# Unpacking 4-bit weights on VectorE: nibbles joined with themselves shifted, in place of separate sizes and signs

**Profile.** How to read it: one execution, slowest core, us unless ns; L and a number is a source line. 1 busy time by engine, 2 the same in 40 slices (tenths; PEclk the granted TensorE clock), 3 DMA queues, 4 the chain that set the end, 5 groups by cost and what they waited for, 6 DMA issues and landing times.

```text
span 933.0 us, 14160 instructions
## 1 busy us (share of the span) xinstructions
PE 858.7 (92%) x4994; PEld 498.8 (53%) x4994; DVE 623.2 (67%) x1246; ACT 593.4 (64%) x964; POOL 640.9 (69%) x645
## 2 busy tenths in 40 slices
PE   2999677779999999999999999999999999999995
PEld 1888444445555555555555555555555555544442
DVE  7789899877666767677766767677677766511102
ACT  3335366776777776666766767676667666686653
POOL 6766544588888788878888888878887887121112
PEclk9999898999999999999999999999999999999998
DMA  5214010343433333433433432323443320000001
GB/s 162 64 49 112 23 35 14 79 82 82 92 75 79 82 67 89 80 88 89 93 91 92 92 71 80 74 70 86 91 89 90 90 70 12 12 12 11 12 12 56
DMA packets 80117, 64.14 MB, mean 69 GB/s; under 512 B 51312, under 2 KB 61168, under 8 KB 79920
## 3 DMA queue, kind: packets, MB, share of 16 engines
q1 hardware_dynamic: 79040, 61.06, 28.1%
q10 hardware_dynamic: 1008, 2.20, 0.8%
HBM read 54.71 MB, written 8.53 MB: 68 GB/s over the span
## 4 chain that ended last, share of the span: by engine, by line
PE 71%; DVE 12%; ACT 7%; POOL 4%; issue 4%; DMA 1%; ACTq 0%; POOLq 0%; DVEq 0%
PE conv L544 18%; PE gate_up L565 12%; PE gate_up L567 12%; PE y_sum L603 6%; PE y_sum L602 6%; PE y_sum L601 6%; ACT pair_hi L695 3%; ACT gate_up L727 3%; PE y_sum L521 2%; PE turn_a L490 2%; POOL pair L826 2%; DVE z L983 2%; DVE o_cols L1002 2%; PE turn_b L490 1%; PE gate_up L544 1%
## 5 line engine op out<-in xcount | busy, mean ns | idle before, releaser
L727 ACT ACTIVATE gate_up<-gate_up,step_scale 128x512 f32<-128x512 f32 x528 | 343.0, 661 | 197.3 <-PE gate_up L567 195.2
L565 PE MATMUL gate_up<-xn_cols,w_gu 128*128 128x512 f16 x704 | 269.1, 382 | 13.9 <-ACT gate_up L727 10.6
L567 PE MATMUL gate_up<-xn_cols,w_gu 128*128 128x512 f16 x704 | 268.4, 381 | 0.0
L544 PE MATMUL conv<-pair_hi,t_in 128*128 128x288 f16 x1184 | 243.9, 290 | 24.5 <-DVE z L991 16.7
L544 PEld LDWEIGHTS conv<-pair_hi,t_in 128*128 128x128 f16 x1184 | 115.7, 99 | 109.3 <-DVE z L991 23.1
L1002 DVE TENSOR_REDUCE o_cols<-z 128x128 f32<-128x1280 f32 x112 | 166.4, 1485 | 3.1 <-issue 0.3
L852 POOL TENSOR_TENSOR pair_lo<-pair,pair_hi 128x1152 f16<-128x1152 f32 x64 | 152.5, 2395 | 12.0 <-ACT pair_hi L695 11.8
L826 POOL TENSOR_TENSOR pair<-c_cols 128x1024 f32<-128x1024 f32 x64 | 144.6, 2260 | 17.7 <-ACT c_cols L679 14.6
L1035 DVE SCALAR_TENSOR_TENSOR silu_g<-gate_up,step_scale,silu_g 128x512 f32<-128x512 f32 x88 | 65.8, 748 | 136.0 <-PE gate_up L567 136.0
L983 DVE TENSOR_TENSOR z<-conv,q_cols 128x512 f32<-128x512 f32 x120 | 82.5, 688 | 79.7 <-PE conv L544 79.1
L544 PE MATMUL conv<-pair_lo,t_in 128*128 128x288 f16 x592 | 122.8, 290 | 0.0
(11 more groups left out here) (163 smaller groups left out, 1256.9 us busy)
## 6 DMA issues: line engine op xcount, KB each, us to landing
c_cols<-ctx_columns SPq DMA_DIRECT2D x24, 384.0 KB, 4.4
q_cols<-x_columns SPq DMA_DIRECT2D x24, 384.0 KB, 5.5
c_in<-ctx SPq DMA_DIRECT2D x64, 128.0 KB
t_in<-toeplitz_taps SPq DMA_DIRECT2D x32, 256.0 KB, 5.6
out<-x SPq DMA_DIRECT2D x64, 128.0 KB
x_in<-x SPq DMA_DIRECT2D x62, 128.0 KB
col_factors<-factor_rows SPq DMA_DIRECT2D x12, 192.0 KB, 4.9
more_factors<-factor_rows SPq DMA_DIRECT2D x12, 192.0 KB, 4.7
```

Source lines behind the costliest of these rows:

```text
L544: mm = pe.matmul(conv_home(head, n)[:, half, 0:PAIRS], w, m[:, head % 2, 2 * b + half, :], start=(b == 0 and part == 0 and m is pair_hi), ...
L565: pe.matmul(bank, w, xn_cols[:, g % 2, 0, k, :], start=(k == 0), stop=False, skip_group_check=(k > 0))
L567: mm = pe.matmul(bank, w, xn_cols[:, g % 2, 1, k, :], start=False, stop=True, skip_group_check=(k > 0))
L727: act.activation(bank, bank, ACT.Copy, scale=step_scale[:, k, up * IC + u:up * IC + u + 1]).then_inc(step_scaled, 1)
```

**Old kernel.**

- median of 3 runs: 933.81 us (933.42 to 934.65)
- profiled execution, its own time: 934.84 us
- its span: 933.0 us
- PE busy: 858.7 us (92%)
- DVE busy: 623.2 us (67%)
- ACT busy: 593.4 us (64%)
- POOL busy: 640.9 us (69%)
- chain that ended last: PE 71%, DVE 12%, ACT 7%, POOL 4%, issue 4%

**Task.**

```python
def _dequant_fp4(packed_i32, scales_f16, group_size):
    w = packed_i32.astype(jnp.uint32)
    nib = w[:, :, None] >> (jnp.arange(8) * 4) & 15
    # LUT: 0, 0.5, 1, 1.5, 2, 3, 4, 6 and the same with a minus sign for nibbles 8 to 15
    vals = _FP4_LUT[nib].reshape(out_f, in_p * 8)
    return vals * repeat(scales_f16.T, group_size, axis=1)

x = x + tanh(g_xattn) * attention(ctx_2048, ctx_2048, layernorm(x))   # causal convolution of products of channels
gate_up = einsum('bsh,oh->bso', layernorm(x), w_gu)                   # w_gu: (2816, 512), from 4 bits
h = silu(gate_up[..., :I]) * gate_up[..., I:]                         # I = 1408
y = einsum('bsi,hi->bsh', h, w_down)                                  # w_down: (512, 1408), from 4 bits
x = x + tanh(g_ffn) * y / sqrt(mean(y * y) + 1e-6)
```

**Modification.**

`gate_bits` no longer shifts the upper 64 partitions of the packed words in place and no longer makes a size and a sign. It masks whole nibbles (with a shift by four on partitions 64 to 127, without one on partitions 0 to 63), and one `scalar_tensor_tensor` joins the nibbles with themselves shifted left by three: bit 3, the sign, then also stands at bit 6. The extra copies of bits are dropped by the mask 0x8E008E00 that follows as before. `down_bits` does the same for the low and the high nibbles. Four VectorE instructions of a gate batch become three, six of a down batch become four.

```diff
             def down_bits(batch):
...
                 words = packed_dn[:, batch * n:(batch + 1) * n]
+                dve.tensor_scalar(dn_nibbles[0][:, 0:n], words, 0x0F0F0F0F, None, ALU.bitwise_and).then_inc(bits_done, 1)
+                dve.tensor_scalar(dn_nibbles[1][:, 0:n], words, 4, 0x0F0F0F0F, ALU.logical_shift_right,
+                                  ALU.bitwise_and).then_inc(bits_done, 1)
                 for odd in range(2):
-                    size, sign = sizes[odd][:, 0:n], signs[odd][:, 0:n]
-                    if odd:
-                        dve.tensor_scalar(size, words, 4, 0x07070707, ALU.logical_shift_right,
-                                          ALU.bitwise_and).then_inc(bits_done, 1)
-                        dve.tensor_scalar(sign, words, 1, 0x40404040, ALU.logical_shift_right,
-                                          ALU.bitwise_and).then_inc(bits_done, 1)
-                    else:
-                        dve.tensor_scalar(size, words, 0x07070707, None, ALU.bitwise_and).then_inc(bits_done, 1)
-                        dve.tensor_scalar(sign, words, 3, 0x40404040, ALU.logical_shift_left,
-                                          ALU.bitwise_and).then_inc(bits_done, 1)
-                for odd in range(2):
-                    size, sign = sizes[odd][:, 0:n], signs[odd][:, 0:n]
-                    dve.wait_ge(bits_done, bits[0] + 2 * odd + 2)
-                    dve.tensor_tensor(size, size, sign, ALU.bitwise_or).then_inc(bits_done, 1)
-                bits[0] += 6
+                    dve.wait_ge(bits_done, bits[0] + 1 + odd)
+                    nibbles = dn_nibbles[odd][:, 0:n]
+                    dve.scalar_tensor_tensor(dn_marked[odd][:, 0:n], nibbles, 3, nibbles, ALU.logical_shift_left,
+                                             ALU.bitwise_or).then_inc(bits_done, 1)
+                bits[0] += 4
...
             def gate_bits(batch):
...
-                words, size, sign = packed_gu[:, at:at + n], gate_size[:, 0:n], gate_sign[:, 0:n]
-
-                dve.tensor_scalar(words[64:P], words[64:P], 4, None, ALU.logical_shift_right).then_inc(bits_done, 1)
-                dve.wait_ge(bits_done, bits[0] + 1)
-                dve.tensor_scalar(size, words, 0x07070707, None, ALU.bitwise_and).then_inc(bits_done, 1)
-                dve.tensor_scalar(sign, words, 3, 0x40404040, ALU.logical_shift_left,
+                words, nibbles, marked = packed_gu[:, at:at + n], gate_nibbles[:, 0:n], gate_marked[:, 0:n]
+                dve.tensor_scalar(nibbles[64:P], words[64:P], 4, 0x0F0F0F0F, ALU.logical_shift_right,
                                   ALU.bitwise_and).then_inc(bits_done, 1)
-                dve.wait_ge(bits_done, bits[0] + 3)
-                dve.tensor_tensor(size, size, sign, ALU.bitwise_or).then_inc(bits_done, 1)
-                bits[0] += 4
+                dve.tensor_scalar(nibbles[0:64], words[0:64], 0x0F0F0F0F, None, ALU.bitwise_and).then_inc(bits_done, 1)
+                dve.wait_ge(bits_done, bits[0] + 2)
+                dve.scalar_tensor_tensor(marked, nibbles, 3, nibbles, ALU.logical_shift_left,
+                                         ALU.bitwise_or).then_inc(bits_done, 1)
+                bits[0] += 3
```

More of the change, by code:

```diff
@@ L246, in flamingo_block @@
         packed_gu = sb("packed_gu", [P, GW], I32)
-        gate_size, gate_sign = x1[:, X1_SLOTS - 2, :].bitcast(I32), x1[:, X1_SLOTS - 1, :].bitcast(I32)
+        gate_nibbles, gate_marked = x1[:, X1_SLOTS - 2, :].bitcast(I32), x1[:, X1_SLOTS - 1, :].bitcast(I32)
         spare = even_words[:, 2 * GW - DW - 6 * DN - 2 * DN:2 * GW]
         packed_dn = spare[:, 0:DW]
-        sizes = [spare[:, DW + n * DN:DW + (n + 1) * DN] for n in (0, 1)]
-        signs = [spare[:, DW + n * DN:DW + (n + 1) * DN] for n in (2, 3)]
+        dn_nibbles = [spare[:, DW + n * DN:DW + (n + 1) * DN] for n in (0, 1)]
+        dn_marked = [spare[:, DW + n * DN:DW + (n + 1) * DN] for n in (2, 3)]
         unpacked = spare[:, DW + 4 * DN:DW + 8 * DN]
@@ L1076, in down_values @@
                         dve.tensor_scalar(words[:, :, odd, late, :],
-                                          sizes[odd][:, 0:n].rearrange("p (t j) -> p t j", t=TB),
+                                          dn_marked[odd][:, 0:n].rearrange("p (t j) -> p t j", t=TB),
                                           1 if late else 9, -0x71FF7200, ALU.logical_shift_left,
@@ L1103, in gate_bits @@
                 dve.wait_ge(gu_loaded[batch > 0], 16)
-                words, size, sign = packed_gu[:, at:at + n], gate_size[:, 0:n], gate_sign[:, 0:n]
-                dve.tensor_scalar(words[64:P], words[64:P], 4, None, ALU.logical_shift_right).then_inc(bits_done, 1)
-                dve.wait_ge(bits_done, bits[0] + 1)
-                dve.tensor_scalar(size, words, 0x07070707, None, ALU.bitwise_and).then_inc(bits_done, 1)
-                dve.tensor_scalar(sign, words, 3, 0x40404040, ALU.logical_shift_left,
-                                  ALU.bitwise_and).then_inc(bits_done, 1)
-                dve.wait_ge(bits_done, bits[0] + 3)
-                dve.tensor_tensor(size, size, sign, ALU.bitwise_or).then_inc(bits_done, 1)
-                bits[0] += 4
+                words, nibbles, marked = packed_gu[:, at:at + n], gate_nibbles[:, 0:n], gate_marked[:, 0:n]
+                dve.tensor_scalar(nibbles[64:P], words[64:P], 4, 0x0F0F0F0F, ALU.logical_shift_right,
+                                  ALU.bitwise_and).then_inc(bits_done, 1)
+                dve.tensor_scalar(nibbles[0:64], words[0:64], 0x0F0F0F0F, None, ALU.bitwise_and).then_inc(bits_done, 1)
[3 more added lines that the diff above has]
+                bits[0] += 3
             def gate_values(batch):
                 first, count = GATE_BATCHES[batch]
-                size = gate_size[:, 0:gate_words(batch)[1]]
+                marked = gate_marked[:, 0:gate_words(batch)[1]]
                 dve.wait_ge(bits_done, bits[0])
@@ L1121, in gate_values @@
                     start = first * P + late * half
-                    dve.tensor_scalar(gate_words_out[:, :, start:start + half], size.rearrange("p (b j) -> p b j", b=LB),
+                    dve.tensor_scalar(gate_words_out[:, :, start:start + half], marked.rearrange("p (b j) -> p b j", b=LB),
                                       1 if late else 9, -0x71FF7200, ALU.logical_shift_left,
```

**After the run.** New time over old: 0.9961, so close to no change.

| | before | after |
|---|---|---|
| median, 11 runs each | 935.37 us (933.42 to 936.36) | 931.36 us (930.29 to 933.04) |
| ratio | | 0.9961, 95% interval 0.9952 to 0.9971 |
| span of the profiled execution | 933.0 us | 929.6 us |
| DVE busy | 623.2 us, 1246 instructions | 616.5 us, 1234 instructions |

What follows compares the result with a forecast made beforehand. VectorE was taken to bound the first 170 us, and a busy TensorE the time from 240 us. Batch savings of at most 2.5 us, part swallowed by GpSimd waits, left 1.5 likeliest: 932.3 us, range 929.0 to 935.5.

Steps and rivals of the forecast that it cites:

- Where the change acts: First 170 us, where the others wait for VectorE: gains there carry to the end; nothing is gained later.
- The length of the steps: Unpacking on VectorE: a gate batch falls from 1.99 to 1.55 us, saving 0.44; a down batch saves some 0.4.
- The sum: About six of nine batches on the chain: 2.5 us at most, part swallowed, leaving 1.0 to 2.0, likeliest 1.5.
- a step that starts behind a long GpSimd operation ends just behind it: VectorE steps in the opening: one caught by a long GpSimd operation ends just behind it, swallowing part of the saving.
- The forecast for the batch near 140 us: Batch at 140 us: the new join starts inside the same GpSimd operation and ends only about 0.3 us earlier.
- The forecast slower case: Moved VectorE steps: two or three fresh 2.3 us GpSimd waits on the chain, about 937 us; slower by over 0.2%: 0.14.
- The forecast lucky case: The new join never waits for GpSimd, giving about 929 us; no separate chance stated.
- faster and no change: Whole kernel time: faster by over 0.2% and within 0.2%, each given chance 0.43.

**Why the prediction was right, and where its sum fell short.**

The main cause of the 3.6 us: the unpacking steps stand on the chain of waits in the opening, and there are fewer of them; in the first traces of the two kernels about half of the gain is their own length, and most of the other half comes from one place, behind the second gate batch, where 0.36 us less on VectorE does two things. TensorE's pause there gets shorter and it is spared a stretch at half clock (1.61 us in those traces), and a small VectorE step is no longer held up for 2.2 us by a GpSimd operation, which would else have taken back 0.77 us of this. With idle masks put into each new batch, so that it had as many steps as the old one, the kernel was at 0.9997 of before (0.9989 to 1.0006). With the second gate batch alone changed, where the steps save 0.36 us, it was 2.0 us faster (0.9979, 0.9969 to 0.9990), and with one old step of that batch only moved to a place where VectorE stood idle, and none removed, 2.8 us faster (0.9970).

**Where the change acts.** The prediction said that VectorE holds up the others only in the first 170 us, and that what is gained there is carried to the end by a TensorE busy all the time. Right: TensorE led by 3.26 us at 240 us and by 3.25 at the end.

**The length of the steps.** Forecast were 0.44 us less in a gate batch (0.34 + 0.46 + 0.75 us from one start to the next, with a join of 0.73), and 0.4 in a down batch. An undisturbed gate batch went from 1.99 to 1.63 us, 0.36 us less, with a join of 0.69; its steps took 0.45 + 0.46 + 0.72, so it was the first mask that was priced 0.11 us too low; an undisturbed down batch from 1.81 (93.39 to 95.20) to 1.41 (91.70 to 93.11). Two masks of 64 rows cost 0.42 us each, as much as masks of 128 rows, as said. Of the change's 4.0 us between the second gate batch and 240 us in the traces, 1.9 are left for the steps' own length (0.35 at the second gate batch and 1.58 behind the third, where smaller shifts against GpSimd are mixed in), inside the 1.0 to 2.0 that the prediction counted for all.

**The step that was missing.** The sum held no term for TensorE's clock, and its 1.5 us was less than half of what came. Ahead of 43.35 us TensorE stood idle for 1.99 us, waiting for the weighing behind the second gate batch; from 44.0 to 47.4 us the granted clock was 0.5 (1.2 GHz), and 18 matmuls took 3.58 us. With the change the pause was 1.64 us, the clock stayed at 1.00 (2.4 GHz), and they took 2.29; over the stretch that is 1.61 us. It could have been seen in the trace of before: a row with 3.58 us beside one of 2.21 us for 18 matmuls of the same kind, and a pause just ahead. It is a matter of odds, not a fixed price: the kernel before, profiled again with a pause of 1.98 us, kept the upper clock. Over four traces with a pause of about 2 us the stretch came three times, over four with 1.64 us or less never; runs with a mean clock of 0.984 or less, a rough count only, were 30 of 62 of the kernels with the long pause against 1 of 35 of those with the shorter one. The Trainium skill, "TensorE: Matmul & The Clock Gate", section "What's actually happening", says that the window in which TensorE's activity is watched runs free and isn't reset when a kernel starts; the two traces of before, with the same pause and different clocks, fit this but don't show it. The stretch isn't worth its 1.61 us by itself: where it was absent from the kernel before, 0.77 us went into a wait for VectorE at once, and 1.00 us was lost by 60 us. That the shorter batch goes with a rare stretch is shown; at which length of the pause it stops was not tried.

**The small step, also missing.** The prediction had no term either for a step behind the batch that slips out of GpSimd's way. A mask of two columns began 0.05 us behind a GpSimd operation and took 2.22 us; with the change it begins 0.31 us ahead and takes 0.38. It was caught in all four traces with a pause of about 2 us and took 0.37 to 0.95 us in the four others. In executions of the kernel before that have the half clock this costs nothing, and in those that don't it costs TensorE 0.77 us (one trace). So the clock and this wait together make the surplus of the second batch; what each gives over many runs was not measured apart, as no kernel changed one without the other.

**GpSimd.** The prediction held that a step that starts behind a long GpSimd operation ends just behind it, for the new join as for the old one. Right: the new join took 2.34 us beside a GpSimd operation of 2.28, and 2.89 us in the third batch with the idle masks put in. The forecast for the batch near 140 us was 0.3 us gained, with the join caught; 0.49 came, and the step caught was the second mask (2.62 us). But the prediction took being caught as a loss that stays or a fresh danger, and left out the gain on the same footing: the third batch's join had started 0.03 us behind a GpSimd operation and took 2.89 us; it now starts 0.11 us ahead and takes 0.70, GpSimd's operation takes 2.83 in place of 2.37, and TensorE is 0.47 us further ahead for good. The Trainium skill, "SBUF — State Buffer", section "SBUF: two separate sides", describes this as a lock that whoever starts first holds for its whole instruction, and names VectorE operations with two SBUF inputs among those that take it; these rows agree in both directions. One pair of rows shows that the recorded starts don't settle who came first: with the shift of the second batch moved ahead, an 11-element step recorded 0.06 us behind a GpSimd operation took 0.15 us, and it was GpSimd's that grew, to 3.12 us from 2.37. It also fits that the weighing, with one input in PSUM, took 0.677 to 0.700 us in all its 128 cases in the kernel before.

**The other sides.** The forecast slower case, two or three fresh waits of 2.3 us on the chain, did not come: some steps were caught anew and others freed. The forecast lucky case, a join that never waits for GpSimd and 929 us, did not come either: a new join waited (2.34 us), and the gain was 3.6 us where that case meant 4.8. The time, 931.36 us, lies in the range, and 0.9 us under the forecast of 932.3, in part by luck; the medians of before over 11 runs are 1.6 us above the 933.81 of its first three, so the gain of 3.6 us is further from the forecast 1.5 than the two times are. That faster and no change were given 0.43 each goes back to the same missing terms: a gain of 1.5 us is 0.16%, just under the 0.2% that parts the two.

**What to carry to other kernels.**

Where an engine on the chain of waits makes TensorE pause, look at the length of the same group of matmuls behind the pause: if it is longer there than elsewhere, the pause costs more than itself, and a few tenths of a microsecond taken from it can return several times as much. Such time need not be removed; moving a 0.42 us step to where VectorE stood idle gave 2.8 us, part of it by waits for GpSimd that happened to fall away. Look then for the next limit behind the pause: here a two-column step that waited 2.2 us for GpSimd stood hidden behind the slow matmuls. And take a clock stretch seen in one trace as one draw: profile twice before pricing it.

**What was not expected of the hardware.**

- A pause of 2 us, behind 5 us in which TensorE was busy throughout, was followed by 3.4 us at half clock in 3 of 4 traces; pauses of 1.3 to 1.6 us in the same place, in none of 4.
- The wait for GpSimd works in both directions and turns on about a tenth of a microsecond: 0.03 us behind cost VectorE 2.2 us, 0.11 us ahead cost GpSimd 0.46 us.
- VectorE steps of 11 and of 2 columns took 2.35 and 2.22 us when they were caught by a GpSimd operation, and 0.15 and 0.38 us when they were not.
